# First stage of an attention and feed-forward kernel: V, Q and K units regrouped, weights reordered, first x tiles loaded as single transfers

## The chip, the cores and the metric

The kernel runs on the eight cores of one Trainium2 chip, each core with its own 8192 rows of x and no exchange between cores. The metric is device time in microseconds of the slowest core.

## What is computed

One layer of attention and feed-forward, each wrapped in layer norms and a residual:

```python
x = x + _layernorm(_L0_attn_ref(_layernorm(x), Wqkv, bqkv, Wo, bo))
x = x + _layernorm(_L0_ffn_ref(_layernorm(x), w1, b1, w2, b2))
...
# attention: per token, over the batch dimension (8 rows of n, 16 heads of 64)
qkv = x @ Wqkv.T + bqkv
energy = jnp.einsum('nqhd,nkhd->nhqk', q, k)
out = jnp.einsum('nhql,nlhd->nqhd', softmax(energy / sqrt(e)), v) ; out @ Wo.T + bo
# feed-forward: two linear layers with 1-bit weights and 8-bit activations, gelu between
```

x has 65536 rows of 1024, Wqkv is 3072 x 1024, w1 is 4096 x 1024 and w2 1024 x 4096. This case is about the first hundred microseconds of the attention part.

## The kernel before

A core's 8192 rows are 64 tiles T of 128 rows; four tiles make a stage (512 rows). The attention part is a loop over 64 slots s (plus a tail), and every engine has a program of its own, written out by hand, with semaphores between them. In slot s TensorE (`tensor_prog`) does the scores of tile s-4 (L416), the attention product of tile s-5, the transposes of tile s+4 (`turn`, 8 matmuls, L368) and six projection units of 8 matmuls of 128x512 each: four units of `proj_qk` (L389: 128 columns of Q or K for the 512 rows of the stage) and two of `proj_v` (L400: 512 columns of V for one tile). A unit fills one of three PSUM banks of `pj`; `bank_free` waits until the unit three before has been copied out. Over the four slots of a stage this makes Q and K (units k = 0 to 15) and V of its four tiles.

The weights `wq` come as six chunks of 512 columns (`load_wq`, L311, GpSimd's queue, with a cast from float32 to bfloat16): chunks 0 and 1 are Q, 2 and 3 are K, 4 and 5 are V. The order is 0, 4, 5, 1, 2, 3; in the first stage slot i needs chunk i for its Q or K units, and slot 0 needs 4 and 5 as well.

SyncE's queue (`sync_prog`) brings x tiles 0 to 3 (L216), each in two transfers of 64 rows, whose access pattern has the dimensions 8 x 8 x 1024 (`x_pair`), then an identity, two biases, tiles 4 to 7 (L238, each as soon as the buffer of tile T-4 has been normalised, semaphore `tNm`); after that it writes V of each tile to a scratch in HBM (`write_v`, L199) and reads it back in another layout (`read_v`, L207). Tiles from 8 on come over GpSimd's queue (`load_x`, L308).

VectorE (`vector_prog`) makes the statistics of a tile (`ln_stats`, L695 to L698), GpSimd the reciprocal root (`rstd`, L301 and L303), VectorE the normalised tile `tn` (`ln_norm`, L705); it also copies V units out (`evac_v`, L715) and does the softmax. In front of the slots it takes the statistics of tiles 0 to 3, then normalises 0 to 3, then has tiles 4 and 5. `vn` has two buffers, so V of tile T is copied out after the write of tile T-2 has landed.

ScalarE (`scalar_prog`) copies transposed tiles out (`evac_t`, L595) and Q and K units (`evac_qk`, two instructions, L547 and L548); from slot 3 on it also prepares the feed-forward weights, three pieces a slot (`prep`). Piece 0 stands in slot 3 right behind the copy of its first unit: it issues the first two loads of `wst` (L556), waits for the first, and takes an absolute sum (L569). The scores of tile 0, at the head of slot 4, wait until all 16 Q and K units of the first stage have been copied out (`qkE` at 16).

Of the kernel before, what the change touches and what calls it, by code (L numbers as in the profile page):

```python
# [14 lines left out]
ACT = mybir.ActivationFunctionType  # L15
# [4 lines left out]
NST = 16  # L20
MEAN_SLOT = 25
LAG_V, LAG_S, LAG_O = 2, 4, 5


class Own:
# [13 lines left out]
def build_program(nst=NST, mean_slot=MEAN_SLOT):  # L39
    s_len = 512 * nst  # L40
    nt = 4 * nst
# [7 lines left out]
    dx = ext("x", [s_len, E])  # L49
# [19 lines left out]
    with ExitStack() as ctx:  # L69
# [108 lines left out]
        def fills_to(it):  # L178
            return min(max(it + 1, 0), nt)

        def w_src(q):
            if q < 32:
                return dw1[128 * (q // 4):128 * (q // 4) + 128, 1024 * (q % 4):1024 * (q % 4) + 1024]
            r0 = 256 * ((q - 32) // 2) + q % 2
            return dw2[r0:r0 + 255:2, :]
# [8 lines left out]

        def sync_prog(sp):
            def write_v(T):
                sp.wait_ge(SM["vE"], 2 * T + 2)
                for l in range(2):
                    sp.dma_start(out=vscr[T, l], in_=vn[T % 2][l:128:2, :]  # L199
                                 ).then_inc(SM["vW%d" % (T % 2)], 16)  # L200
# [10 lines left out]
                sp.wait_ge(SM["oE"], 4 * hb + 4)  # L211
                sp.dma_start(out=oscr[hb], in_=oT[hb % 2][:]).then_inc(SM["oF"], 16)

            for T in range(4):
                for p in range(2):
                    sp.dma_start(out=xs[T][64 * p:64 * p + 64, :], in_=x_pair(T)[p]).then_inc(SM["xF%d" % T], 16)  # L216
            sp.dma_start(out=idb[:], in_=did).then_inc(SM["idL"], 16)
            sp.dma_start(out=bqk[:], in_=dbqk).then_inc(SM["cL"], 16)
            sp.dma_start(out=bvb[:], in_=dbv.partition_broadcast(128)).then_inc(SM["cL"], 16)
            def rows(t, j):  # L220
# [11 lines left out]
                    sp.wait_ge(SM["zE"], j - 1)  # L232
                sp.dma_start(out=xb[j % 2][:], in_=rows(dx, j)).then_inc(SM["xbL%d" % (j % 2)], 16)

            for T in range(4, 8):
                sp.wait_ge(SM["tNm"], T - 3)
                for p in range(2):
                    sp.dma_start(out=xs[T - 4][64 * p:64 * p + 64, :], in_=x_pair(T)[p]).then_inc(SM["xF%d" % (T - 4)], 16)  # L238
            sp.dma_start(out=idh[:], in_=dih).then_inc(SM["ihL"], 16)
            for s in range(nt + LAG_O):  # L240
                if 1 <= s <= nt:
                    write_v(s - 1)
                if 0 <= s - LAG_V < nt:
                    read_v(s - LAG_V)
                if s >= LAG_O + 4 and (s - LAG_O) % 4 == 0:
                    flush_o((s - LAG_O) // 4 - 1)
                if s == nt - 1:
                    sp.wait_ge(SM["w8S0"], 16 * 32)
                    sp.wait_ge(SM["w8S1"], 16 * 32)
                    sp.dma_start(out=bob[:], in_=dbo.partition_broadcast(128)).then_inc(SM["boL"], 16)  # L250
                    sp.wait_ge(SM["oF"], 16)
                    load_o(0)
                    load_xb(0)
# [40 lines left out]
        def pool_prog(g):  # L294
# [17 lines left out]
                            in_=dwq[:, 512 * c:512 * c + 512].rearrange("(a p) f -> p a f", p=128)  # L312
                            ).then_inc(SM["wqL%d" % c], 16)

            for c in (0, 4, 5, 1, 2, 3):
                load_wq(c)
            for T in range(4):
                rstd(T)
# [43 lines left out]
        def tensor_prog(t):  # L362
# [8 lines left out]
            def bank_free(n):  # L371
                if n >= 3:
                    s, u = divmod(n - 3, 6)
                    if u < 4:
                        t.wait_ge(SM["qkE"], 4 * s + u + 1)
                    else:
                        t.wait_ge(SM["vE"], 2 * s + u - 3)

            def proj_qk(s, u):
                st, i = divmod(s, 4)  # L380
                k = 4 * i + u
                n = 6 * s + u
                if k == 0:
                    t.wait_ge(SM["tE"], 4 * st + 4)
                if st == 0 and u == 0:
                    t.wait_ge(SM["wqL%d" % i], 16)
                bank_free(n)
                for et in range(8):
                    ins = t.matmul(pj[:, n % 3, :], wq[:, et, 128 * k:128 * k + 128],  # L389
                                   tT[st % 2][:, et, :], start=(et == 0), stop=(et == 7))  # L390
                ins.then_inc(SM["pjR"], 1)

            def proj_v(s, half):
                st, i = divmod(s, 4)
                n = 6 * s + 4 + half
# [58 lines left out]
                fill[0] += 1  # L454

            t.wait_ge(SM["idL"], 16)
            for T in range(4):
                turn(T)
            for s in range(nt + LAG_O):
                if 0 <= s - LAG_S < nt:  # L460
                    scores(s - LAG_S)
                if s < nt:
# [68 lines left out]
        def scalar_prog(s):  # L531
            own = Own(s, SM["sO"])

            def evac_qk(sl, u):
                st, i = divmod(sl, 4)
                k = 4 * i + u
                n = 6 * sl + u
                s.wait_ge(SM["pjR"], n + 1)
                if n == 0:
# [51 lines left out]
            def evac_t(T):  # L591
                s.wait_ge(SM["tX"], T + 1)
                if T >= 8 and T % 4 == 0:
                    s.wait_ge(SM["pjR"], 24 * (T // 4 - 1))
                s.activation(tT[(T // 4) % 2][:, :, 128 * (T % 4):128 * (T % 4) + 128], pX[:],  # L595
                             ACT.Copy).then_inc(SM["tE"], 1)

            fill = [0]

# [81 lines left out]
        def vector_prog(v):  # L681
# [7 lines left out]
            def ln_stats(T):  # L689
                i = T % 4  # L690
                if T < 8:
                    v.wait_ge(SM["xF%d" % i], 32 * (T // 4 + 1))
                else:
                    v.wait_ge(SM["xL%d" % i], 32 * (T // 4 - 1))
                own.done(v.bn_stats(bnx[:, i, 0:6], xs[i][:, 0:512]))  # L695
# [10 lines left out]
                                ALU.subtract, ALU.mult).then_inc(SM["tNm"], 1)  # L706

            def evac_v(T, half):
                n = 6 * T + 4 + half
# [154 lines left out]

            for T in range(4):
                ln_stats(T)
            for T in range(4):
                ln_norm(T)
            ln_stats(4)
            ln_norm(4)  # L870
            ln_stats(5)
            for s in range(nt + LAG_O):
# [9 lines left out]
                if 1 <= s <= nt:  # L882
                    evac_v(s - 1, 1)
                if 0 <= s - LAG_S < nt:
                    soft_a(s - LAG_S)
# [96 lines left out]
```

## Time and profile before

| what | us |
|---|---|
| median of three runs | 3102.87 |
| lowest and highest run | 3044.84, 3112.92 |
| the profiled execution | 3043.79 |
| span of its slowest core (core 2), first to last instruction | 3042.2 |
| spans of all eight cores | 3026.7 to 3042.2 |

The profiled execution is the one that every duration here comes from. The span lies 1.6 us below its time. A busy share is the part of the span in which an engine works; the granted clock is that of TensorE as a share of full speed.

### The profile page before, as it was taken

How to read it: one execution, taken by the hardware profiler on the slowest of the kernel's cores; microseconds unless marked ns; L12 is line 12 of the kernel's file. 1: busy time of each engine (PE TensorE's matmuls, PEld its weight loads, DVE VectorE, ACT ScalarE, POOL GpSimd, SP SyncE). 2: the span in 40 equal slices, each digit the busy share in tenths (PEclk: the TensorE clock that was granted, in tenths of full speed). 3: DMA queues.
4: the chain of work that ended last, by engine and by line, in shares of the span. 5: the costliest groups of instructions: out<-in, count | busy, mean ns of one | idle time of the engine just before them, and what ended most of it. 6: DMA issues, size and time to landing. Idle time of an engine off the chain costs nothing.

```text
span 3042.2 us, 55373 instructions; the slowest of 8 cores (3026.7 to 3042.2 us)
## 1 busy us (share of the span) xinstructions
PE 2830.7 (93%) x18246; PEld 1500.1 (49%) x18434; DVE 2586.0 (85%) x4096; ACT 1639.1 (54%) x1942; POOL 514.8 (17%) x1088
## 2 busy tenths in 40 slices
PE   3999999999868999999999999999999999999996
PEld 1444444444434555555555555555555555555553
DVE  2688788888678999999999999999999899999984
ACT  2788798999764344344444444434434434434432
POOL 2111111111001111211211211211111111121110
PEclk9999999999979999999999999999999999999998
DMA  9798877777773222222222222222222222222212
GB/s 164 193 230 230 214 186 199 196 206 189 173 223 84 66 75 78 65 77 77 66 76 74 70 74 74 72 72 77 72 70 76 74 68 74 79 66 76 74 44 55
DMA packets 332380, 335.13 MB, mean 110 GB/s; under 512 B 231872, under 2 KB 246208, under 8 KB 329664
## 3 DMA queue, kind: packets, MB, share of 16 engines
q1 hardware_dynamic: 280720, 217.74, 27.0%
q10 hardware_dynamic: 27648, 75.51, 9.0%
q0 software_dynamic: 23728, 38.32, 5.9%
q8 instruction: 151, 2.47, 0.4%
q14 instruction: 133, 1.09, 0.1%
HBM read 197.21 MB, written 75.50 MB: 90 GB/s over the span
## 4 chain that ended last, share of the span: by engine, by line
DVE 47%; PE 27%; issue 16%; ACT 5%; DMA 2%; DVEq 2%; SPq 0%; POOL 0%; another core or an unknown queue 0%; ACTq 0%; POOLq 0%
PE pj L389 14%; DVE gsq L862 7%; PE pj L400 7%; DVE gm L838 5%; DVE hb L833 5%; DVE gq L855 5%; DVE sv L807 3%; DVE zb L795 2%; DVE fb L785 2%; DVE fb L762 2%; DVE yb L774 2%; PE pF L519 1%; DVE bnz L800 1%; ACT gT L610 1%; ACT hb L666 1%
## 5 line engine op out<-in xcount | busy, mean ns | idle before, releaser
L505 PE MATMUL pH<-w,uT 128*128 128x512 fp8e4 x4096 | 972.3, 381 | 73.7 <-DVE hb L833 64.5
L519 PE MATMUL pF<-w,gT 128*128 128x512 fp8e4 x4096 | 969.7, 380 | 12.4 <-ACT gT L610 10.4
L666 ACT ACTIVATE hb<-hb 128x512 f32<-128x512 f32 x512 | 320.1, 625 | 1159.2 <-DVE hb L833 1159.2
L519 PEld LDWEIGHTS pF<-w,gT 128*128 128x128 bf16 x4096 | 586.8, 143 | 337.6 <-issue 19.7
L505 PEld LDWEIGHTS pH<-w,uT 128*128 128x128 bf16 x4096 | 392.8, 98 | 570.4 <-issue 134.2
L389 PE MATMUL pj<-tT,wq 128*128 128x512 bf16 x1929 | 463.1, 384 | 26.8 <-issue 13.1
L833 DVE SCALAR_TENSOR_TENSOR hb<-pH,two,b1b 128x512 f32<-128x512 f32 x512 | 379.4, 741 | 21.9 <-PE pH L505 14.7
L838 DVE TENSOR_REDUCE gm<-hb 128x1 f32<-128x512 f32 x512 | 346.3, 676 | 35.0 <-ACT hb L666 34.7
L389 PEld LDWEIGHTS pj<-tT,wq 128*128 128x128 bf16 x2048 | 189.6, 99 | 226.2 <-issue 24.1
L610 ACT ACTIVATE gT<-gT,mmag 128x1024 bf16<-128x1024 f16 x256 | 290.3, 1134 | 17.0 <-DMA gT<-gsq 17.0
L400 PE MATMUL pj<-wq,tT 128*128 128x512 bf16 x1019 | 235.9, 384 | 11.9 <-DMA wq<-wqT 7.6
L862 DVE STREAM_TRANSPOSE gsq<-gq 128x2048 f32<-128x2048 f32 x64 | 238.2, 3722 | 0.4 <-DVE gq L855 0.4
L679 ACT ACTIVATE gsq<-hb 128x4096 bf16<-128x4096 f32 x64 | 230.8, 3606 | 0.0
L440 PE MATMUL pY<-wo,ol 128*128 128x512 bf16 x960 | 219.1, 381 | 3.9 <-DVE sc L725 0.3
L742 DVE STREAM_TRANSPOSE pT<-pn 32x512 bf16<-32x512 bf16 x256 | 179.9, 703 | 14.4 <-DVE pn L736 11.7
L358 POOL TENSOR_SCALAR pts<-two 128x1 f32<-128x1 f32 x64 | 12.3, 193 | 927.1 <-ACT gsq L679 927.1
L400 PEld LDWEIGHTS pj<-wq,tT 128*128 128x128 bf16 x1024 | 100.7, 99 | 136.8 <-issue 21.1
L855 DVE TENSOR_SCALAR gq<-hb,sv 128x4096 f16<-128x4096 f32 x64 | 150.6, 2353 | 11.6 <-DVE sv L851 11.5
L715 DVE TENSOR_TENSOR vn<-pj,bvb 128x512 bf16<-128x512 f32 x128 | 88.3, 691 | 81.1 <-PE pj L400 80.5
L440 PEld LDWEIGHTS pY<-wo,ol 128*128 128x128 bf16 x1024 | 97.9, 98 | 107.9 <-issue 2.6
L341 POOL TENSOR_TENSOR two<-pts,nhalf 128x1 f32<-128x1 f32 x64 | 138.7, 2167 | 9.8 <-POOL pts L339 0.4
L343 POOL TENSOR_SCALAR pts<-mvz 128x1 f32<-128x1 f32 x64 | 14.3, 223 | 705.9 <-DVE mvz L803 705.9
(97 smaller groups left out, 2899.7 us busy)
## 6 DMA issues: line engine op xcount, KB each, us to landing
gT<-gsq SPq DMA_DIRECT2D x1024, 64.0 KB, 2.0
wst<-w1T ACTq DMA_DIRECT2D x64, 512.0 KB, 6.6
wst<-w2T ACTq DMA_DIRECT2D x64, 512.0 KB, 6.6
xb<-x SPq DMA_DIRECT2D x64, 512.0 KB
out<-fb SPq DMA_DIRECT2D x64, 512.0 KB
xs<-x POOLq DMA_DIRECT2D x112, 256.0 KB, 7.0
vscr<-vn SPq DMA_DIRECT2D x128, 128.0 KB, 6.7
vh<-vscr SPq DMA_DIRECT2D x128, 128.0 KB, 7.1
```

The source lines that it names most:

```text
L389: ins = t.matmul(pj[:, n % 3, :], wq[:, et, 128 * k:128 * k + 128], tT[st % 2][:, et, :], start=(et == 0), stop=(et == 7))
L400: ins = t.matmul(pj[:, n % 3, :], tT[st % 2][:, et, 128 * i:128 * i + 128], wq[:, et, 2 * E + 512 * half:2 * E + 512 * half + 512], start= ...
L440: ins = t.matmul(pY[:, 512 * half:512 * half + 512], ol[y % 3][:, et, :], wo[:, et, 512 * half:512 * half + 512], start=(et == 0), stop=(e ...
L505: ins = t.matmul(pH[:, n % 3, :], uT[b % 2][:, et, :], w1[:, et, 512 * ch:512 * ch + 512], start=(et == 0), stop=(et == 7))
L519: ins = t.matmul(pF[:, 512 * half:512 * half + 512], gT[c % 2][:, :, kt], w2[:, kt, 512 * half:512 * half + 512], start=(kt == 0), stop=(k ...
L610: s.activation(part, part.bitcast(F16), ACT.Identity, bias=mmag[:, 0:1]).then_inc(SM["gQ"], 1)
L666: s.activation(hb[:, 512 * c:512 * c + 512], hb[:, 512 * c:512 * c + 512], ACT.Gelu).then_inc(SM["gE"], 1)
L679: s.activation(gsq[:], hb[:], ACT.Square, accum_out=ssg[b % 2][:]).then_inc(SM["sQ"], 1)
L833: v.scalar_tensor_tensor(hb[:, 512 * c:512 * c + 512], pH[:, n % 3, :], k1[b % 2][:, 0:1], b1b[:, 512 * c:512 * c + 512], ALU.mult, ALU.ad ...
L838: own.done(v.tensor_reduce(gm[:, c:c + 1], hb[:, 512 * c:512 * c + 512], AX, ALU.max, apply_absolute_value=True))
L855: v.tensor_scalar(gq[:], hb[:], gca[:, 0:1], MAGIC, ALU.mult, ALU.add).then_inc(SM["gR"], 1)
L862: v.transpose(gsq[:].bitcast(F32).rearrange("p (b t k) -> p k b t", b=4, t=32), gq[:].bitcast(F32).rearrange("p (k b i) -> p k b i", b=4, ...
```

## The change

In the first stage alone (slots 0 to 3) the order is another one. TensorE does all V units first, in the order of the list `V_FIRST` (tile, half): both V units of tiles 0 and 1 half by half, then those of tiles 2 and 3; then in four groups the Q and K units of slot s with the transposes of tile s+4 between the second and the third. The function `unit` gives each unit its place in the row of banks, and `bank_free` waits by it. The weights are loaded V first (4, 5, 0, 1, 2, 3). Tiles 0 to 7 come as one transfer each, with the dimensions 16 x 8 x 1024; the rows then lie in another order in the tile, so for these tiles `evac_t` copies in two instructions that put them back. SyncE issues the identity behind tile 0, and tile T+4 behind the write of V of tile T. VectorE does statistics and norm tile by tile, then the eight V copies, then tiles 4 to 8. From slot 4 on everything is as before.

```diff
+V_FIRST = [(0, 0), (1, 0), (0, 1), (1, 1), (2, 0), (2, 1), (3, 0), (3, 1)]
...
+        def unit(s, u):
+            if s >= 4:
+                return 6 * s + u
+            return 8 + 4 * s + u if u < 4 else V_FIRST.index((s, u - 4))
+
+        def v_done(T):
+            return 2 * T + 2 if T >= 4 else V_FIRST.index((T, 1)) + 1
...
+            def load_x16(T):
+                sp.dma_start(out=xs[T % 4][:], in_=dx[128 * T:128 * T + 128, :].rearrange("(r c) e -> c r e", r=8)
+                             ).then_inc(SM["xF%d" % (T % 4)], 16)
+            load_x16(0)
             sp.dma_start(out=idb[:], in_=did).then_inc(SM["idL"], 16)
+            for T in range(1, 4):
+                load_x16(T)
...
-            for T in range(4, 8):
-                sp.wait_ge(SM["tNm"], T - 3)
-                for p in range(2):
-                    sp.dma_start(out=xs[T - 4][64 * p:64 * p + 64, :], in_=x_pair(T)[p]).then_inc(SM["xF%d" % (T - 4)], 16)
+            for T in range(4):
+                write_v(T)
+                sp.wait_ge(SM["tNm"], T + 1)
+                load_x16(T + 4)
...
-            for c in (0, 4, 5, 1, 2, 3):
+            for c in (4, 5, 0, 1, 2, 3):
                 load_wq(c)
...
+                    if n - 3 < 8:
+                        t.wait_ge(SM["vE"], n - 2)
+                    elif n - 3 < 24:
+                        t.wait_ge(SM["qkE"], n - 10)
...
-            for T in range(4):
-                turn(T)
-            for s in range(nt + LAG_O):
+            for T, half in V_FIRST:
+                if half == 0 and T == 0:
+                    turn(0)
+                    turn(1)
+                elif half == 0 and T == 2:
+                    turn(2)
+                    turn(3)
+                proj_v(T, half)
+            for s in range(4):
+                proj_qk(s, 0)
+                proj_qk(s, 1)
+                turn(s + 4)
+                proj_qk(s, 2)
+                proj_qk(s, 3)
+            for s in range(4, nt + LAG_O):
...
+                for p in range(2):
+                    ins = s.activation(dst[:, :, 64 * p:64 * p + 64].rearrange("q a (c r) -> q a c r", r=8),
+                                       pX[:].rearrange("q a (c p r) -> q a p c r", p=2, r=8)[:, :, p],
+                                       ACT.Copy)
...
             for T in range(4):
                 ln_stats(T)
-            for T in range(4):
                 ln_norm(T)
-            ln_stats(4)
-            ln_norm(4)
-            ln_stats(5)
+            for T, half in V_FIRST:
+                evac_v(T, half)
+            for T in range(4, 9):
+                ln_stats(T)
+                ln_norm(T)
+            ln_stats(9)
```

On TensorE, at the head of its program, these are the rows before (`pX` takes transposes, `pj<-tT,wq` are Q and K units, `pj<-wq,tT` V units, and x counts matmuls):

```order
L368 MATMUL pX<-idb,tn 128x128 x32
L389 MATMUL pj<-tT,wq 128x512 x16
L368 MATMUL pX<-idb,tn 128x128 x8
L389 MATMUL pj<-tT,wq 128x512 x16
L400 MATMUL pj<-wq,tT 128x512 x16
L389 MATMUL pj<-tT,wq 128x512 x16
```

and these the rows of the changed kernel, up to its third group of Q and K units:

```order
L381 MATMUL pX<-idb,tn 128x128 x16
L419 MATMUL pj<-wq,tT 128x512 x32
L381 MATMUL pX<-idb,tn 128x128 x16
L419 MATMUL pj<-wq,tT 128x512 x32
L406 MATMUL pj<-tT,wq 128x512 x16
L381 MATMUL pX<-idb,tn 128x128 x8
L406 MATMUL pj<-tT,wq 128x512 x32
```

The eight V units (64 matmuls) have moved ahead of all Q and K units, and the transposes of tiles 2 and 3 behind the first four of them.

On SyncE's queue, from its start, these are the rows before (`xs` is an x tile, `vscr` the scratch for V):

```order
L216 DMA xs<-x 64x1x1024 x8
L217 DMA idb<-ident 128x128
L218 DMA bqk_sb<-bqk 128x16
L219 DMA bvb<-bv 128x1024
L238 DMA xs<-x 64x1x1024 x8
L239 DMA idh<-ident 128x128
L199 DMA vscr<-vn 64x1024 x4
```

and these of the changed kernel:

```order
L224 DMA xs<-x 128x1x1024
L228 DMA idb<-ident 128x128
L224 DMA xs<-x 128x1x1024 x3
L231 DMA bqk_sb<-bqk 128x16
L232 DMA bvb<-bv 128x1024
L208 DMA vscr<-vn 64x1024 x2
L224 DMA xs<-x 128x1x1024
```

Tile 4 has moved behind the first write of V, and so on in turn up to tile 7.

On VectorE, from the statistics of the fourth tile on, these are the rows before:

```order
L698 BN_AGGR mvx<-bnx 128x2
L705 TENSOR_SCALAR tn<-xs,mvx,rsx 128x1024 x4
L695 BN_STATS bnx<-xs 128x6
L696 BN_STATS bnx<-xs 128x6
L698 BN_AGGR mvx<-bnx 128x2
```

and these of the changed kernel:

```order
L736 BN_AGGR mvx<-bnx 128x2
L743 TENSOR_SCALAR tn<-xs,mvx,rsx 128x1024
L753 TENSOR_TENSOR vn<-pj,bvb 128x512 x8
L733 BN_STATS bnx<-xs 128x6
L734 BN_STATS bnx<-xs 128x6
```

The eight V copies now stand between the norm of tile 3 and the statistics of tile 4.

## Rows read from the trace of the kernel before

**Rows 1.** The page's head and its busy times by engine.

```profile
span 3042.2 us, 55373 instructions; the slowest of 8 cores (3026.7 to 3042.2 us)
PE 2830.7 (93%) x18246; PEld 1500.1 (49%) x18434; DVE 2586.0 (85%) x4096; ACT 1639.1 (54%) x1942; POOL 514.8 (17%) x1088
```

**Rows 2.** Chain of waits, first 130 us: start, length, what ended it.

```profile
5.93 22.52 DMA xs<-x
...
31.63 11.41 DMA xs<-x
...
52.87 7.36 another core or an unknown queue
...
64.04 1.97 another core or an unknown queue
...
92.56 6.23 DMA wst<-w1T
```

**Rows 3.** Timeline, 0 to 42 us: start, length, engine, line.

```profile
9.32 0.69 DVE L695 BATCH_NORM_STATS2 bnx<-xs 128x6 f32<-128x512 f32 x1 [5.83 <-DMA xs<-x]
...
28.55 0.69 DVE L695 BATCH_NORM_STATS2 bnx<-xs 128x6 f32<-128x512 f32 x1 [4.56 <-DMA xs<-x]
...
31.01 1.01 PE L368 MATMUL pX<-idb,tn 128*128 128x128 bf16 x8 [31.01 <-DVE tn L705]
...
40.23 1.02 ACT L595 ACTIVATE tT<-pX 128x1024 bf16<-128x1024 bf16 x1 [1.25 <-PE pX L368]
...
41.51 5.01 PE L389 MATMUL pj<-tT,wq 128*128 128x512 bf16 x16 [1.37 <-ACT tT L595]
```

**Rows 4.** DMA view, 16 to 28 us: packets, MB, share of 16 engines.

```profile
q0 software_dynamic: 1261, 1.27, 70.9%
q1 hardware_dynamic: 353, 1.03, 43.3%
```

**Rows 5.** The tile wq, 0 to 200 us: its six loads, TensorE's waits, landing.

```profile
L311 POOL DMA_DIRECT2D wq<-wqT x6: 893/907/1127, 1.6 to 6.2; - x6
...
  DMA wq<-wqT: 9.8, 2
...
DMA to landing us min/median/max: 26.6/59.1/71.6
```

**Rows 6.** Timeline, 43 to 73 us.

```profile
43.13 0.69 DVE L695 BATCH_NORM_STATS2 bnx<-xs 128x6 f32<-128x512 f32 x1 [6.63 <-DMA xs<-x]
...
46.01 0.81 DVE L705 TENSOR_SCALAR tn<-xs,mvx,rsx 128x1024 bf16<-128x1024 f32 x1 [1.28 <-POOL rsx L303]
...
60.47 3.57 PE L400 MATMUL pj<-wq,tT 128*128 128x512 bf16 x8 [7.60 <-DMA wq<-wqT]
...
66.25 6.28 PE L389 MATMUL pj<-tT,wq 128*128 128x512 bf16 x16 [2.21 <-DMA wq<-wqT]
...
72.37 0.61 PE L368 MATMUL pX<-idb,tn 128*128 128x128 bf16 x8
```

**Rows 7.** Windows of 5 us; after the engines' busy times: granted clock, DMA share, GB/s.

```profile
50.00:55.00 5.00, 2.87 (x14) 1.07 (x11) 2.16 (x4) 2.28 (x4) 2.02 (x4) 1.00 1.01 117
...
60.00:65.00 5.00, 3.57 (x8) 1.02 (x8) 1.18 (x3) 0.00 (x0) 1.80 (x4) 0.50 0.79 146
65.00:70.00 5.00, 3.75 (x9) 1.35 (x10) 1.96 (x4) 0.08 (x1) 1.97 (x4) 0.50 0.75 153
```

**Rows 8.** Timeline, 76 to 131 us.

```profile
76.27 3.62 PE L400 MATMUL pj<-wq,tT 128*128 128x512 bf16 x16
...
98.88 1.06 ACT L569 ACTIVATE wr<-wst 128x1024 bf16<-128x1024 f32 x1 [4.96 <-DMA wst<-w1T]
...
103.91 0.69 ACT L547 ACTIVATE kT<-pj,bqk_sb 64x512 bf16<-64x512 f32 x1
104.55 0.69 DVE L715 TENSOR_TENSOR vn<-pj,bvb 128x512 bf16<-128x512 f32 x1 [10.83 <-PE pj L400]
104.61 0.69 ACT L548 ACTIVATE kT<-pj,bqk_sb 64x512 bf16<-64x512 f32 x1
...
106.81 0.66 PE L416 MATMUL pS<-kT,qT 72*32 72x32 bf16 x64
...
118.37 0.66 PE L416 MATMUL pS<-kT,qT 72*32 72x32 bf16 x64
```

**Rows 9.** The tile vscr (writes and reads of V), 0 to 130 us: landing.

```profile
DMA to landing us min/median/max: 2.0/5.8/12.3
```

More of the change, by code:

```diff
@@ L196, in write_v @@
             def write_v(T):
-                sp.wait_ge(SM["vE"], 2 * T + 2)
+                sp.wait_ge(SM["vE"], v_done(T))
                 for l in range(2):
@@ L233, in load_xb @@
                 sp.dma_start(out=xb[j % 2][:], in_=rows(dx, j)).then_inc(SM["xbL%d" % (j % 2)], 16)
-            for T in range(4, 8):
-                sp.wait_ge(SM["tNm"], T - 3)
-                for p in range(2):
-                    sp.dma_start(out=xs[T - 4][64 * p:64 * p + 64, :], in_=x_pair(T)[p]).then_inc(SM["xF%d" % (T - 4)], 16)
+            for T in range(4):
+                write_v(T)
+                sp.wait_ge(SM["tNm"], T + 1)
+                load_x16(T + 4)
             sp.dma_start(out=idh[:], in_=dih).then_inc(SM["ihL"], 16)
             for s in range(nt + LAG_O):
-                if 1 <= s <= nt:
+                if 5 <= s <= nt:
                     write_v(s - 1)
@@ L373, in bank_free @@
                     s, u = divmod(n - 3, 6)
-                    if u < 4:
+                    if n - 3 < 8:
+                        t.wait_ge(SM["vE"], n - 2)
+                    elif n - 3 < 24:
+                        t.wait_ge(SM["qkE"], n - 10)
+                    elif u < 4:
                         t.wait_ge(SM["qkE"], 4 * s + u + 1)
@@ L381, in proj_qk @@
                 k = 4 * i + u
-                n = 6 * s + u
+                n = unit(s, u)
                 if k == 0:
@@ L394, in proj_v @@
                 st, i = divmod(s, 4)
-                n = 6 * s + 4 + half
+                n = unit(s, 4 + half)
+                if st == 0:
+                    t.wait_ge(SM["tE"], s + 1)
                 if s == 0:
@@ L536, in evac_qk @@
                 k = 4 * i + u
-                n = 6 * sl + u
+                n = unit(sl, u)
                 s.wait_ge(SM["pjR"], n + 1)
-                if n == 0:
+                if sl == 0 and u == 0:
                     s.wait_ge(SM["cL"], 32)
@@ L594, in evac_t @@
                     s.wait_ge(SM["pjR"], 24 * (T // 4 - 1))
-                s.activation(tT[(T // 4) % 2][:, :, 128 * (T % 4):128 * (T % 4) + 128], pX[:],
-                             ACT.Copy).then_inc(SM["tE"], 1)
+                dst = tT[(T // 4) % 2][:, :, 128 * (T % 4):128 * (T % 4) + 128]
+                if T >= 8:
+                    s.activation(dst, pX[:], ACT.Copy).then_inc(SM["tE"], 1)
+                    return
+                for p in range(2):
+                    ins = s.activation(dst[:, :, 64 * p:64 * p + 64].rearrange("q a (c r) -> q a c r", r=8),
+                                       pX[:].rearrange("q a (c p r) -> q a p c r", p=2, r=8)[:, :, p],
+                                       ACT.Copy)
+                ins.then_inc(SM["tE"], 1)
             fill = [0]
@@ L691, in ln_stats @@
                 if T < 8:
-                    v.wait_ge(SM["xF%d" % i], 32 * (T // 4 + 1))
+                    v.wait_ge(SM["xF%d" % i], 16 * (T // 4 + 1))
                 else:
@@ L708, in evac_v @@
             def evac_v(T, half):
-                n = 6 * T + 4 + half
+                n = unit(T, 4 + half)
                 v.wait_ge(SM["pjR"], n + 1)
@@ L866, in vector_prog @@
                 ln_stats(T)
-            for T in range(4):
                 ln_norm(T)
-            ln_stats(4)
-            ln_norm(4)
-            ln_stats(5)
-            for s in range(nt + LAG_O):
+            for T, half in V_FIRST:
[4 more added lines that the diff above has]
+            ln_stats(9)
+            for s in range(4, nt + LAG_O):
                 if s == mean_slot:
@@ L881, in vector_prog @@
                     v.reciprocal(wsc[:], wmean[:]).then_inc(SM["mS"], 1)
-                if 1 <= s <= nt:
+                if 5 <= s <= nt:
                     evac_v(s - 1, 1)
```

1 line of the change is left out of this document (removed).

## The prediction

> **What bounds the kernel now.** I read the head of the page first. TensorE is busy for 2830.7 of 3042.2 us [rows 1], so over the whole span only 7% is left, and the question is how much of it lies in the stretch that the change touches. The chain of waits of the first 130 us shows that: it is made of transfers until 66 us. 22.5 us wait for the first four x tiles, 11.4 for tile 4, 7.4 and 2.0 for two pieces named "unknown queue", and later 6.2 for the first feed-forward weight [rows 2]. The timeline and the view of the tile wq say what the two are: TensorE waits 9.8 us for weight chunks, 7.60 at 60.47 (chunk 5) and 2.21 at 66.25 (chunk 1) [rows 5, 6]. TensorE's first projection starts at 41.51 [rows 3], the scores of tile 0, at the head of slot 4, at 106.81, those of tile 1 at 118.37 [rows 8]. From slot 4 on the order is the old one, so **the whole effect is read at one point: when the scores of tile 0 start.** I found no wait behind it on a fixed time, so what is gained or lost there I carry to the end.
>
> **The x transfers.** Statistics of tile 0 start at 9.32, those of tile 3 at 28.55 [rows 3], so a tile takes (28.55 - 9.32) / 3 = 6.4 us. Between 16 and 28 us the weight queue q0 moves 1261 packets, 0.709 x 16 x 12 us / 1261 = 108 ns each, and the x queue q1 353 [rows 4]. Engines that serve both in turn pass one packet of each, so 353 of the 1261 went beside x packets. The other 908 took 908 x 0.108 = 98 us, which over 12 us is 8.2 engines with no x at all. So x runs on half of the engines, as many as its pattern has in its first dimension (8). With 16 there I take half the time, 3.2 us a tile. Tile 0 then lands at 9.3 - 3.2 = 6.1 and tile 3 at 15.7.
>
> Statistics, root and norm of one tile, done alone, take 43.13 to 46.82 = 3.7 us [rows 6]. VectorE now does them tile by tile: tile 3 is normalised at 6.1 + 4 x 3.7 = 20.9, against 37 before.
>
> **The weights.** Chunks 5 and 1 land when the two waits end, at 60.2 and 66.0 [rows 2]; the last load, issued at 6.2, lands 71.6 us later, at 77.8 [rows 5]. Free of x a chunk takes 5.9 us (two in 11.8). Six are 35.4. From a start at about 3, 77.8 - 3 - 35.4 = 39.4 us went to the slower half's other work: eight x tiles and a bias as large as one, 4.4 us each, so 2.2 each over 16 engines. Chunk 4 lands at 3 + 5.9 + 5 x 2.2 = 20, chunk 5 at 26. Then tiles 4 to 7 and the V writes (half a tile each) come in between, one pair a chunk, 5.9 + 2.2 + 1.1 = 9.2: chunks 0, 1, 2, 3 at 35, 44, 53, 62.
>
> **TensorE's way to slot 4.** A unit takes 3.57 us at the low clock (60.47, granted 0.50) and 1.81 at full (two in 3.62) [rows 6 to 8].
> - Two V units with chunk 4 from 20, at the low clock: to 27. Two with chunk 5, one of them still slow: 32.5. Transposes of tiles 2 and 3 with ScalarE's copies between them: 35.5. Four V units: 43. VectorE's last V copy (0.69) ends at 44.
> - Here is the price of the new order. Statistics of tile 4 are queued behind that last copy, so tile 4 is normalised at 47.7. Q and K units of slot 0 start at 43 (chunk 0 has been there since 35), two are done at 46.6, the transposes wait until 47.7, and slot 0 ends at 52.
> - A slot of four units and 0.6 of transposes is 7.8 us; ScalarE's copies for it, 4 x 1.40 + 1.4, are 7.0 [rows 8] and lie beside it. Slots 1 and 2: 60 and 67.5, with chunks 1 and 2 early enough. The first unit of slot 3 ends at 69.5.
> - Now ScalarE decides: copy of that unit 1.5 (71), wait for the first feed-forward weight 6.2 [rows 2] (77), absolute sum 1.2, three more unit copies and a tile copy, 5.6: 84. The scores start then. Before, the same chain ended at 105.3 (copy at 104.61), with V units of slot 3 beside it until 106.8 [rows 8]; now TensorE has nothing beside it and idles some 7 us.
> - Behind such a gap TensorE starts at the low clock: after the wait at 60.47, 24 matmuls took 9.85 us where full clock needs 5.4 [rows 6, 8]. I add 2 us, as a shorter gap at 98 us was there before too.
>
> Scores at **86 against 106.8: 21 us less.** From the profiled execution, 3043.79 - 21 = **3023 us**. That execution stands with the lowest of the runs shown (3044.84), 59 us under their median of 3102.87.
>
> **What I could not read, from both sides.**
> - The two-part copy of a transposed tile: the old one takes 1.02 [rows 3]; two of a Q or K copy's length (0.69) would be 1.4. For tiles 0 to 7 that is 0 to 8 x 0.4 = 3 us; I take 0 but for the last, as the copies lie beside weight waits or TensorE's slot. If that cover goes, the 3 us come on top.
> - The V write now gates: V of tile 2 is copied out only after the write of tile 0 has landed, and the writes share SyncE's queue with tiles 4 and 5. A landing took 2.0 to 12.3 us [rows 9]. I take 3, near the short end, since the queues are even now; at 12.3 VectorE's last copy, and all after it, is 8 us later.
> - The first feed-forward weight: 6.2 here. With no mask or x transfer beside it 4 seems the least, with more of them 9: -2 to +3.
> - Clock: 0 (the gap costs what the old one did) to 5.
>
> Added up one-sidedly, scores between 78 and 100, so the forecast's own range is 3014 to 3037.
>
> **Rival 1: the x transfers were on all engines already**, or one transfer of 128 rows is no quicker for another reason, so the weights land as before, the third at 60, the last at 78. Then Q and K start at 60; slot 3's first unit ends at 60 + 3 x 7.8 + 1.8 = 85, scores at 101.5: 5 us gained, **3038**. The Trainium skill, "DMA: Bandwidth & Descriptors", Rules for kernel authors, says just this of two transfers to halves of the partitions: both halves use all sixteen engines, so joining them would only save issue time. By that rule this rival would hold. The trace speaks against it here: 8.2 engines without x [rows 4]. For it speaks that at 50 to 55 us the engines were full (1.01) at only 117 GB/s [rows 7], so something other than the split slowed packets there. Chance 0.14.
>
> **Rival 2, slower than before: TensorE stays at the low clock through the whole first stage.** The new order breaks its work into bursts between waits. At 60 to 70 us the clock stood at 0.50, that is 1.2 GHz, while it worked in bursts of 3.57 and 3.75 us [rows 7]. All units at 3.57: 20 + 21 units x 3.57 + eight sets of transposes at 1.0 [rows 3] = 103, then ScalarE's 14.5 and the slow start: 120, which is 13 us late, **3057**. It decides from about 12 slow units of the 24 (each 1.8 us over). Against it: from 72 us on, with units back to back, full speed came back within one slot [rows 6, 8]. The Trainium skill names this pattern in "TensorE: Matmul & The Clock Gate", HAM oscillation; no run here shows it for a whole stage yet. Chance 0.05.
>
> **Rival 3: the gain is given back.** Slot 4 starts earlier, but tiles 8 to 11 and the masks stand behind all weights on GpSimd's queue; if tile 8 lands after 85, or masks do, the scores or the transposes of slot 4 wait for them. By my times the weights are through at 62 and four masks and tile 8 need some 10 more. If this holds, half is lost: **3033**. Chance 0.08.
>
> **How the numbers follow.** Forecast 0.73, rivals 0.14, 0.05, 0.08. Faster or slower by over 2% (61 us, about what a measurement of this kernel can tell from no change) needs more than any case gives: the 61 would put the scores at 46, before the last chunks can land. The runs shown of one kernel differ by 68 us, though, so a comparison of few runs may come out on either side: faster 0.07, same 0.89, slower 0.04. The low end of the range, 3008, is the forecast's with some more for quicker weights. The high end takes in rivals 1 to 3 and a median that stands as far above the sum as that of before does: 3023 + 59 = 3082, so 3086.
>
> **What would show it.** Right: statistics of tiles 0 to 3 some 3.7 us apart and done by 21; first V unit near 20; no wait of TensorE for weights after 45; a wait of TensorE near 47 for tile 4's norm; a wait of ScalarE near 71 for the feed-forward weight; scores at 82 to 90, and from there the same slots of about 12 us. Wrong: x tiles still 6.4 us apart (rival 1), granted clock 0.5 between 45 and 70 (rival 2), TensorE or VectorE waiting for tile 8 or the masks after 80 (rival 3), or V copies that wait for the writes.

## The result, and the profile after

Thirteen runs of each kernel: a median of 3034.56 us against 3046.57, and a ratio of 0.9974 with a 95% interval of 0.9962 to 0.9985. By the ratio that is 8 us less, where 21 were forecast; the two medians, which are of all thirteen runs, lie 12 apart. The ratios and the table below leave out runs and cores that a lower clock made longer, but four ratios still count one such run, and by the medians of the counted runs these four are 0.9987 (two masks late), 0.9970 (weight issued early), 0.9944 (reads, preparation, V buffers) and 0.9978 (x transfers only, preparation later).

The page of the changed kernel begins:

```profile
span 3036.8 us, 55569 instructions; the slowest of 8 cores (3013.7 to 3036.8 us)
## 1 busy us (share of the span) xinstructions
PE 2848.3 (94%) x18434; PEld 1499.6 (49%) x18434; DVE 2586.3 (85%) x4096; ACT 1639.7 (54%) x1950; POOL 513.3 (17%) x1088
```

The shares hardly moved, so the first 130 us have to be read. This is the timeline of the slowest core, core 3 (start, length, engine, line, and in brackets the idle time before and what ended it; L435 are the scores of tiles 0, 1 and 2):

```profile
7.01 0.69 DVE L733 BATCH_NORM_STATS2 bnx<-xs 128x6 f32<-128x512 f32 x1 [3.52 <-DMA xs<-x]
...
12.03 0.69 DVE L733 BATCH_NORM_STATS2 bnx<-xs 128x6 f32<-128x512 f32 x1 [1.36 <-DMA xs<-x]
...
13.20 1.09 ACT L631 ACTIVATE tT<-pX 128x512 bf16<-128x512 bf16 x2
...
19.34 0.68 DVE L733 BATCH_NORM_STATS2 bnx<-xs 128x6 f32<-128x512 f32 x1
...
22.20 0.81 DVE L743 TENSOR_SCALAR tn<-xs,mvx,rsx 128x1024 bf16<-128x1024 f32 x1 [1.27 <-POOL rsx L316]
...
24.46 4.93 PE L419 MATMUL pj<-wq,tT 128*128 128x512 bf16 x16 [7.55 <-DMA wq<-wqT]
...
41.83 1.29 DVE L753 TENSOR_TENSOR vn<-pj,bvb 128x512 bf16<-128x512 f32 x2 [6.71 <-DMA vscr<-vn]
...
47.36 1.29 DVE L753 TENSOR_TENSOR vn<-pj,bvb 128x512 bf16<-128x512 f32 x2 [4.25 <-DMA vscr<-vn]
...
51.44 0.81 DVE L743 TENSOR_SCALAR tn<-xs,mvx,rsx 128x1024 bf16<-128x1024 f32 x1 [1.28 <-POOL rsx L316]
...
73.87 5.30 PE L406 MATMUL pj<-tT,wq 128*128 128x512 bf16 x16 [2.61 <-DMA wq<-wqT]
...
76.56 4.45 ACTq L587 DMA_DIRECT2D wst<-w1T  x1
...
88.31 1.06 ACT L600 ACTIVATE wr<-wst 128x1024 bf16<-128x1024 f32 x1 [10.40 <-DMA wst<-w1T]
...
95.03 0.69 PE L435 MATMUL pS<-kT,qT 72*32 72x32 bf16 x64 [11.96 <-ACT kT L579]
...
108.44 0.66 PE L435 MATMUL pS<-kT,qT 72*32 72x32 bf16 x64
...
120.62 0.66 PE L435 MATMUL pS<-kT,qT 72*32 72x32 bf16 x64
```

The head came out nearly as forecast. Tile 3 is normalised at 23.0 (37 before), the first V unit starts at 24.5; before, the first projection of any kind started at 41.5 [rows 3]. From there it slips. V copies wait 6.7 and 4.3 us for the V writes, chunk 3 of the weights comes at 73.6, and ScalarE waits 10.4 us for the first feed-forward weight. The scores of tile 0 start at 95.0, not at 86.

The chain of waits names the same three transfers in order of time (start, length, what; the "unknown queue" ends where chunk 3 lands):

```profile
36.85 10.41 DMA vscr<-vn
...
71.27 2.37 another core or an unknown queue
...
76.56 11.66 DMA wst<-w1T
```

Before, the last of these was 6.23 long [rows 2].

What was gained at the scores of tile 2 is carried to the end, as the prediction took for granted: in the mean over the cores they start at 121.0 instead of 128.6, 7.6 us earlier, and those of tile 40 at 591.4 instead of 599.0, again 7.6.

### The profile page after: what moved, and what is told of

It reads as the page before. It is cut to its first block, busy times and chain, and to the rows that moved or that the text cites. A ratio compares the mean times of both kernels' runs of the same rounds, so it can differ in the third digit from the quotient of the medians.

```text
span 3036.8 us, 55569 instructions; the slowest of 8 cores (3013.7 to 3036.8 us)
## 1 busy us (share of the span) xinstructions
PE 2848.3 (94%) x18434; PEld 1499.6 (49%) x18434; DVE 2586.3 (85%) x4096; ACT 1639.7 (54%) x1950; POOL 513.3 (17%) x1088
## 3 DMA queue, kind: packets, MB, share of 16 engines
q14 instruction: 133, 1.09, 0.1%
## 4 chain that ended last, share of the span: by engine, by line
DVE 47%; PE 26%; issue 16%; ACT 6%; DMA 3%; DVEq 2%; SPq 0%; POOL 0%; ACTq 0%; another core or an unknown queue 0%; POOLq 0%
PE pj L406 14%; DVE gsq L900 7%; PE pj L419 6%; DVE gm L876 5%; DVE hb L871 5%; DVE gq L893 5%; DVE sv L845 3%; DVE zb L833 2%; DVE fb L823 2%; DVE fb L800 2%; DVE yb L812 2%; ACT gT L648 1%; DVE bnz L838 1%; PE pF L550 1%; PE pH L536 1%
## 5 line engine op out<-in xcount | busy, mean ns | idle before, releaser
L536 PE MATMUL pH<-w,uT 128*128 128x512 fp8e4 x4096 | 972.4, 381 | 73.6 <-DVE hb L871 64.2
L406 PE MATMUL pj<-tT,wq 128*128 128x512 bf16 x2048 | 480.6, 384 | 13.8 <-ACT kT L579 6.0
L419 PE MATMUL pj<-wq,tT 128*128 128x512 bf16 x1024 | 236.5, 384 | 13.4 <-DMA wq<-wqT 8.9
L459 PE MATMUL pY<-wo,ol 128*128 128x512 bf16 x1024 | 233.2, 381 | 0.0
L780 DVE STREAM_TRANSPOSE pT<-pn 32x512 bf16<-32x512 bf16 x256 | 179.9, 703 | 14.4 <-DVE pn L774 11.7
L893 DVE TENSOR_SCALAR gq<-hb,sv 128x4096 f16<-128x4096 f32 x64 | 150.6, 2353 | 11.6 <-DVE sv L889 11.5
```

The costliest lines, as they stand in the source:

```text
L459: ins = t.matmul(pY[:, 512 * half:512 * half + 512], ol[y % 3][:, et, :], wo[:, et, 512 * half:512 * half + 512], start=(et == 0), stop=(e ...
L536: ins = t.matmul(pH[:, n % 3, :], uT[b % 2][:, et, :], w1[:, et, 512 * ch:512 * ch + 512], start=(et == 0), stop=(et == 7))
L893: v.tensor_scalar(gq[:], hb[:], gca[:, 0:1], MAGIC, ALU.mult, ALU.add).then_inc(SM["gR"], 1)
```

## The experiments

In the table, times are means over the cores of a profile, each read from that core's trace; a ratio is to the kernel before, on the same chip, and the last four kernels were run with it on another chip than the first eight experiments. "First weight" is the time from issue to landing of the first feed-forward weight; "slot 6" is the start of the scores of tile 2.

| kernel | chunk 3 lands | first weight | scores of tile 0 | slot 6 | ratio (95%) |
|---|---|---|---|---|---|
| before | 77.2 | 5.6 | 104.5 | 128.6 | 1 |
| changed | 71.7 | 12.0 | 93.5 | 121.0 | 0.9974 (0.9962 to 0.9985) |
| reads of V late (cores 4 to 7) | 68.7 | 14.5 | 92.7 | 119.6 | 0.9972 (0.9960 to 0.9983) |
| two masks late | 70.1 | 8.6 | 88.7 | 121.6 | 1.0001 (0.9966 to 1.0036) |
| weight issued early (cores 2 to 7) | 71.9 | 18.7 | 90.0 | 117.8 | 0.9974 (0.9956 to 0.9992) |
| order only, x in pairs | 76.8 | 10.7 | 100.0 | 127.3 | 0.9991 (0.9978 to 1.0005) |
| preparation later | 72.0 | 7.5 | 82.8 | 110.5 | 0.9944 (0.9925 to 0.9964) |
| four V buffers | 72.4 | 13.6 | 95.8 | 124.3 | 0.9982 (0.9971 to 0.9993) |
| x transfers only, old order | 66.3 | 10.0 | 91.9 | 118.6 | 0.9964 (0.9930 to 0.9998) |
| reads, preparation, V buffers (cores 0 to 3) | 68.3 | 8.8 | 77.8 | 102.6 | 0.9959 (0.9932 to 0.9986) |
| before, preparation later | 75.7 | 4.9 | 98.6 | 122.3 | 0.9991 (0.9980 to 1.0003) |
| x transfers only, preparation later | 66.2 | 4.9 | 91.6 | 115.4 | 0.9987 (0.9968 to 1.0005) |
| masks from SBUF, preparation later | 70.7 | 8.8 | 81.3 | 107.2 | 0.9943 (0.9923 to 0.9963) |
| preparation, masks, reads | 67.5 | 6.0 | 78.3 | 104.1 | 0.9937 (0.9920 to 0.9954) |

**Reads of V late.** In the changed kernel SyncE issues the first reads of V from 51.5 on, as soon as it is through with the x tiles; before, the first stood at 82. They move in packets of 128 bytes.

```diff
+                if s == LAG_V:
+                    sp.wait_ge(SM["qkE"], 16)
                 if 0 <= s - LAG_V < nt:
                     read_v(s - LAG_V)
```

> The changed kernel with the reads of V of tiles 0 to 2 held back until all Q and K units of the first stage are copied out. Theory 1 (the early reads, thousands of small packets that each take a turn on an engine, delay chunk 3 of the weights, tile 8 and the first feed-forward weight): chunk 3 lands near 67 instead of 73.6 us, the first feed-forward weight within 8 us of its issue instead of 11.7, and the scores of tile 0 start near 88 on the slowest core instead of 95.0; time some 5 us below the changed kernel. Rival (the four mask transfers, whose packets take 0.9 to 1.1 us, are the ones that block the engines there): chunk 3 and the scores stay within 2 us of the changed kernel, 72 to 75 and 93 to 97.

Chunk 3 landed 3 us earlier, half of what theory 1 asked for, but the first weight took even longer, and scores and time stayed. The weight was issued at 71.4 instead of 74.7 in the mean and landed at 85.9 instead of 86.7. The reads cost chunk 3 some time and are not what sets the scores. On core 4 of this run:

```profile
67.26 8.92 ACTq L589 DMA_DIRECT2D wst<-w1T  x1
...
84.56 1.06 ACT L602 ACTIVATE wr<-wst 128x1024 bf16<-128x1024 f32 x1 [15.96 <-DMA wst<-w1T]
```

The load could be issued 8 us earlier (67.3 against 75.4 on the same core of the changed kernel), it took 8.92 us to issue (6.08 there), and ScalarE's wait took the gain.

**Two masks late.**

```diff
+            masks(0, "mskL")
             for T in range(4, nt):
                 rstd(T)
+                if T == 9:
+                    masks(1, "msk1")
...
+                if T == 4:
+                    t.wait_ge(SM["msk1"], 32)
```

> The changed kernel with two of the four mask transfers (those for the buffers of the second stage) issued behind the root of tile 9 instead of with the others. Theory 2 (masks block the engines): between 65 and 76 us half of the slow 4096-byte packets are gone, 3 to 4 us a engine; chunk 3 lands near 70, scores near 91. Theory 1 (the reads block): chunk 3 and scores stay, 72 to 75 and 93 to 97.

Here the first weight came in 8.6 us instead of 12.0, and scores at 88.7, somewhat better than theory 2 said. So masks are a good part of what held that load. But slot 6 started no earlier than in the changed kernel (121.6 against 121.0). The timeline of core 3 shows why:

```profile
81.74 1.06 ACT L607 ACTIVATE wr<-wst 128x1024 bf16<-128x1024 f32 x1 [11.03 <-DMA wst<-w1T]
...
96.35 1.06 ACT L607 ACTIVATE wr<-wst 128x1024 bf16<-128x1024 f32 x1 [6.94 <-DMA wst<-w1T]
```

A later weight piece now waits 6.9 us, until 96.35, beside the masks that were put off (landed at 90.3 and 93.9 here). On this core, what had been won at the scores went back to ScalarE's next wait.

**Weight issued early.**

```diff
-                if q == 0:
-                    load_w(0)
-                    load_w(1)
...
+                    if u == 0 and sl == 2:
+                        load_w(0)
+                        load_w(1)
```

> The changed kernel with ScalarE's first two feed-forward weight loads issued a slot earlier (behind the first unit of slot 2, near 66 us), the rest of its order untouched. If ScalarE's 10.4 us wait for the first weight is what the scores wait for in the end: that wait falls under 4 us, scores near 88, time some 5 us below the changed kernel. Rival (the DMA engines are full anyway, so the megabyte put ahead only pushes chunk 3, the masks and tile 8 back by as much): chunk 3 lands at 76 or later, scores at 93 or later.

Neither side was right. The load took 18.7 us instead of 12.0, so ten microseconds of head start gave 3.5 at the scores and 3.2 at slot 6; chunk 3 was not pushed back. The ratio is that of the changed kernel, but its interval, 0.9956 to 0.9992, is too wide to deny such a gain, and the trace shows one: the scores of tile 40 start at 586.0 in the mean, 5.4 us earlier than in the changed kernel. Issuing early helped here by about half of the head start.

**Order only, x in pairs.**

```diff
             def load_x16(T):
-                sp.dma_start(out=xs[T % 4][:], in_=dx[128 * T:128 * T + 128, :].rearrange("(r c) e -> c r e", r=8)
-                             ).then_inc(SM["xF%d" % (T % 4)], 16)
+                for p in range(2):
+                    sp.dma_start(out=xs[T % 4][64 * p:64 * p + 64, :], in_=x_pair(T)[p]).then_inc(SM["xF%d" % (T % 4)], 16)
...
```

> The new order of units and weights alone: tiles 0 to 7 are loaded in the two transfers of 64 rows as before, with the one-part copy. If the spread of the x transfers over all engines carries the gain (my prediction's first step): tiles 6.4 us apart, the first chunk lands at 27 or later, the slow half of the engines delivers the last chunk at 77 or later, and the scores start at 101 or later, a time within 4 us of the kernel before. Rival (the order alone carries it): scores at 97 or earlier, a time like that of the changed kernel.

Tiles 0 to 3 are 6.6 us apart again, chunk 3 lands as in the kernel before (76.8 against 77.2), and the interval takes in 1. These are the first and the last of the four starts, on its slowest core:

```profile
9.74 0.69 DVE L733 BATCH_NORM_STATS2 bnx<-xs 128x6 f32<-128x512 f32 x1 [6.25 <-DMA xs<-x]
...
29.55 0.69 DVE L733 BATCH_NORM_STATS2 bnx<-xs 128x6 f32<-128x512 f32 x1 [2.83 <-DMA xs<-x]
```

The order alone brings at most a few microseconds.

**Preparation later.**

```diff
...
-                    return min(64, 3 * max(sl - 3, 0))
+                    return min(64, 3 * max(sl - 4, 0))
...
                 for q in todo:
                     prep(q)
+                if sl == 3:
+                    load_w(0)
+                    load_w(1)
```

> The changed kernel with the preparation of the feed-forward weights begun a slot later (in slot 4; its first two loads are issued behind the last copy of slot 3, and the last of the 64 sums come four in slot 24 instead of three). Theory 3 (in the changed kernel the scores of tile 0 wait in the end for ScalarE, and ScalarE for the first feed-forward weight, 11.7 us from issue): with no such wait the scores start near 84 on the slowest core, set by chunk 3 of the weights (73.6) and the four units and copies behind it, and slot 6 starts near 112 instead of 121; time 6 to 9 us below the changed kernel. Rival (all that transfers is bound by the engines until 110 us, so whatever is taken from the front waits behind it): the scores start earlier, but slot 6 still starts at 119 or later, and the time is that of the changed kernel.

Theory 3 holds: scores at 82.8 in the mean, slot 6 at 110.5, and 17 us below the kernel before. On core 3:

```profile
73.19 5.30 PE L406 MATMUL pj<-tT,wq 128*128 128x512 bf16 x16 [2.48 <-DMA wq<-wqT]
...
82.53 0.86 ACTq L587 DMA_DIRECT2D wst<-w1T  x2
...
84.15 0.66 PE L435 MATMUL pS<-kT,qT 72*32 72x32 bf16 x64 [1.77 <-ACT kT L579]
...
93.08 1.06 ACT L597 ACTIVATE wr<-wst 128x1024 bf16<-128x1024 f32 x1
```

The chain from chunk 3 to the scores is 11 us instead of 21, and the first sum at 93.08 has no wait ahead of it. The scores of tile 40 start at 583.5, 7.9 us earlier than in the changed kernel.

**Four V buffers.**

```diff
+        spare = oT[1][:].rearrange("p a b c -> p (a b c)")
+        vbuf += [spare[:, 0:1024], spare[:, 1024:2048]]
...
-                if half == 0 and T >= 2:
+                if half == 0 and T >= 4:
                     v.wait_ge(SM["vW%d" % (T % 2)], 32 * (T // 2))
...
```

> The changed kernel with four buffers for V in the first stage (two of them in an output buffer that is idle then), so that no V copy waits for a write to land; reads of V wait for both writes of their pair. If the wait on the V writes is part of the loss: VectorE's waits of 6.7 and 4.3 us for the writes go, its last V copy ends near 44 instead of 48.7, tile 4 is normalised 4 us earlier, and the scores start 3 to 5 us earlier, near 91. Rival (chunk 3 of the weights and the first feed-forward weight set the scores anyway): the copies are earlier, the scores are not, 93 to 97.

The rival holds: no V copy waits for a write, and the scores are no earlier. What this wait costs is covered by the wait for later chunks.

**x transfers only, old order.** The kernel before, with `load_x16` for tiles 0 to 7 and the two-part copy.

```diff
+            for T in range(4):
+                load_x16(T)
...
-                for p in range(2):
-                    sp.dma_start(out=xs[T - 4][64 * p:64 * p + 64, :], in_=x_pair(T)[p]).then_inc(SM["xF%d" % (T - 4)], 16)
+                load_x16(T)
...
```

> The kernel before with only the x loads changed: tiles 0 to 7 as one transfer each and the two-part copy, the old order of units and weights. By my prediction's first step the tiles come 3 us apart, the second half of the engines no longer lags, and the last weight chunk lands near 62 to 70 instead of 78; the waits for chunks 5 and 1 at 60 and 66 go, and the scores start near 92 to 96. If the order is what makes use of it, the scores start at 100 or later.

It does what the whole change does (ratio 0.9964), with chunk 3 at 66. What ends here instead is on the chain of waits of its slowest core:

```profile
34.35 45.29 DMA xs<-x
```

This is tile 8, which stands behind weights and masks on GpSimd's queue. In the old order VectorE takes its statistics, at 79.7, ahead of the V copies of slot 2, so these start at 81.3 only.

**Reads, preparation and V buffers together.** The three edits above in one kernel.

> The changed kernel with three edits together: reads of V of tiles 0 to 2 held back until the Q and K copies of the first stage are done, preparation of the feed-forward weights begun a slot later, four V buffers. If the three waits are what separates the changed kernel from my forecast: the scores start at 82 or earlier, slot 6 at 110 or earlier, and the time is 10 us or more below the changed kernel. If the transfer engines bound the whole stretch: scores earlier, slot 6 at 118 or later, time within 4 us of the changed kernel.

Scores at 77.8 and slot 6 at 102.6, so the transfer engines do not bound the stretch by themselves. In time neither case is met: the ratio's interval takes in that of the later preparation alone, so the lead of 8 us over it at slot 6 is not shown to reach the end, and where it goes was not followed.

**The same late preparation on the kernel before**, as a control.

```diff
-                if q == 0:
-                    load_w(0)
-                    load_w(1)
...
-                    return min(64, 3 * max(sl - 3, 0))
+                    return min(64, 3 * max(sl - 4, 0))
...
+                if sl == 3:
+                    load_w(0)
+                    load_w(1)
```

> The kernel before with nothing changed but the feed-forward weight preparation begun a slot later (as in the run of the changed kernel with the same edit, which took 0.9944 of the kernel before). Theory: before the change ScalarE's wait for that weight was 4 to 5 us and partly beside V units, so this alone is worth 3 to 5 us, a ratio of 0.998 to 0.999, and the change itself then brings 12 us or more on top of it. Rival: the later preparation is the whole gain whatever stands in front of it: a ratio of 0.995 or less.

0.9991: 3 us, with an interval that takes in 1, against 9 us that the same edit is worth in the changed kernel (0.9974 to 0.9944). Slot 6 is 6.3 us earlier, of which 3.1 are left at tile 40's scores: in the later preparation four of the 64 sums stand in slot 24, and from the scores of tile 21 to those of tile 22 it takes 15.0 us in the mean here (15.4 in the changed kernel with the same edit), where both kernels without it take 13.4.

**x transfers only, with the later preparation.** The old order with `load_x16`, and the edit just shown.

> The kernel before with the x loads of the change and the later preparation, but the old order of units and weights. If the order of the change is what lets the stretch end early once ScalarE no longer waits: slower than the same with the new order (ratio 0.9944), at 0.996 or more, with V copies held by tile 8's late landing near 77 us. If the order is worth nothing: 0.9945 or less.

Slot 6 at 115.4, 5 us behind the same with the new order (110.5), and tile 40's scores at 589.1, 5.6 behind (583.5). The ratio is 0.9987, and its interval just clears that of 0.9944, which was measured on another chip. So the order has a worth once ScalarE no longer waits; with the wait there, slot 6 is no earlier with it (121.0) than without (118.6).

**Masks from SBUF.**

```diff
+            sp.dma_start(out=msk[:, 0, :], in_=dqm).then_inc(SM["mskS"], 16)
+            sp.dma_start(out=msk[:, 1, :], in_=dkm).then_inc(SM["mskS"], 16)
...
-                            in_=src[:, None, :].broadcast_to([8, 64, 128])).then_inc(SM["mskL"], 16)
+                            in_=msk[:, src, None, :].broadcast_to([8, 64, 128])).then_inc(SM["mskL"], 16)
```

> The changed kernel with the later preparation, and the four mask transfers read from a small tile in SBUF instead of HBM, all else the same. If the 0.9 to 1.1 us of a 4096-byte mask packet come from all cores reading the same few rows of HBM: packets near 0.3 us, masks landed by 74 instead of 79.7 (mean of the cores), tile 8 by 77 instead of 82. If they come from the writes to eight partitions: unchanged within 2 us.

The masks landed at 79.8 in the mean, against 79.7 with the later preparation alone. Between 65 and 75 us the weight queue of this run and of the changed kernel, each on its slowest core, read (packets, MB, share of 16 engines):

```profile
q0 software_dynamic: 459, 0.69, 92.8%
```

```profile
q0 software_dynamic: 404, 0.66, 97.8%
```

That is 0.928 x 16 x 10 us / 459 = 323 ns a packet here and 387 there, over all packets of the queue, the last ones of chunk 3 and the first of tile 8 among them. Its packets of 4096 bytes alone, masks and tile 8, took 0.90 us here and 0.97 there in the mean; packets of the same size that brought x took 0.25 between 7 and 15 us in the changed kernel. Reading the same rows of HBM is not what makes the masks slow. That it is the write to eight partitions was not tried by itself.

**Preparation, masks and reads.** The later preparation, the reads held back, and the second stage's masks behind tile 12.

```diff
+                if s == LAG_V:
+                    sp.wait_ge(SM["qkE"], 16)
...
+                if T == 12:
+                    masks(1, "msk1")
...
+                if T == 4:
+                    t.wait_ge(SM["msk1"], 32)
...
+                    return min(64, 3 * max(sl - 4, 0))
...
```

> The changed kernel with the later preparation, the early reads of V held back, and the two masks of the second stage put behind the root of tile 12. If masks and reads only moved the waits because ScalarE's chain of weight pieces came next, then with that chain later they count: scores near 77 (mean of the cores; 82.8 with the later preparation alone), slot 6 at 107 or earlier, ratio to the kernel before 0.993 or less. Otherwise 0.994 to 0.996.

Scores at 78.3, slot 6 at 104.1, ratio 0.9937: 19 us below the kernel before, the lowest ratio of all, though its interval overlaps that of the later preparation alone. With ScalarE's chain out of the way the first weight lands in 6.0 us.

## Why the prediction was wrong

The direction and the place were right, and the size was not: 8 us instead of 21. On the slowest core the scores of tile 0 start at 95.0 where I had 86, and 3.4 us more were given back in slots 4 and 5. The measured 3034.56 lies in the range of 3014 to 3037 and beside the 3033 of rival 3, but by luck: the wait that rival 3 named did not come, and the terms that failed are others. Step by step:

- **The x transfers** went as worked out. Between 7 and 15 us the two queues of the changed kernel read

```profile
q1 hardware_dynamic: 381, 1.35, 64.2%
q0 software_dynamic: 462, 0.47, 42.5%
```

  381 packets against 462, nearly one for one, where it was 353 against 1261 between 16 and 28 us before [rows 4]: by this count all engines now serve both. In the same 7 to 15 us the x queue of the kernel before moved 0.72 MB instead of 1.35:

```profile
q1 hardware_dynamic: 338, 0.72, 44.7%
```

  Tiles 0 to 3 come (19.34 - 7.01) / 3 = 4.1 us apart by VectorE's statistics, where I had 3.2 to 3.7, against 6.6 in pairs. Rival 1 falls. The Trainium skill's sentence in "DMA: Bandwidth & Descriptors", Rules for kernel authors, that two transfers to halves of the partitions use all sixteen engines, does not hold for this pattern: two transfers that begin with a dimension of 8 did not by the packet counts, and joined into one with 16 in front the tiles came at 4.1 us instead of 6.6. That it is the dimension and not the joining rests on those counts; a pair with 16 in front was not run. The runs with the order alone (0.9991) and with the x transfers alone (0.9964) show that this part, and not the order, brought the gain. The two-part copy cost next to nothing: 1.09 us against 1.02.
- **The first V chunks** landed at 24.3 and 30.6 rather than 20 and 26. This is small.
- **V writes.** I took 3 us for a landing; the copies waited 6.7 and 4.3, which is within the upper end that I kept. It made tile 4's norm 4.5 us late (52.2 instead of 47.7), but the four-buffer run shows that this cost nothing in the end: it lay beside the wait for weights.
- **Chunk 3** came at 73.6, not 62. I had counted tiles and V writes between the chunks but not the reads of V, which the new order of SyncE's queue issues at 51.5 instead of 82. Of the 11.6 us, 4.3 were there at the first chunk, and holding the reads back brought 3; the rest I did not take apart. TensorE waited 2.6 us for this chunk, after 45, where I had no such wait, and the first unit of slot 3 ended at 76.4 instead of 69.5.
- **The step that failed is ScalarE's**: "wait for the first feed-forward weight 6.2". That number came from a load issued at 92.6, when masks and tile 8 had landed. The change moves it to 76.6, among the masks (landed at 79.0 in the mean), tile 8 and the reads; it took 11.7, above the 9 that I had kept as upper end. So the weight was there at 88.3, where my sum had 77, and from the end of slot 3's first unit to the scores it took 18.6 us instead of 14.5. Of the 9 us that the scores are late against the forecast, the late chunk 3 makes 7 and this wait 4, less the 2 that I had added for the clock. But an earlier chunk 3 alone would have helped little: where it landed 3 us earlier (reads of V late) the weight landed only 0.8 earlier, so it is the weight that sets the scores. With half of the masks put off it took 8.6 us in the mean. The later preparation takes the wait out of the chain: the scores then start at 84.2 on the core shown above, and the time is 17 us below. That is not the forecast come true, since its 86 had 7.4 us of this wait and sum in it; without them it would have been near 79, and chunk 3 is what keeps it from there.
- **What lies behind.** Before, slots 4 and 5 took 11.6 and 12.5 us in the mean, after the change 13.6 and 13.9, so 3.4 of the 11.0 us at the scores were given back; I had allowed 2 for the clock. The windows of the changed kernel show that cost begin (in each row the third figure from the end is the granted clock):

```profile
50.00:55.00 5.00, 2.59 (x19) 1.46 (x19) 2.37 (x5) 2.52 (x5) 1.72 (x5) 1.00 1.11 212
...
75.00:80.00 5.00, 5.00 (x23) 2.16 (x22) 0.00 (x0) 1.37 (x2) 0.00 (x0) 0.66 1.07 167
...
90.00:95.00 5.00, 0.00 (x0) 0.00 (x0) 0.00 (x0) 4.86 (x9) 0.23 (x1) 0.50 1.07 213
95.00:100.00 5.00, 4.87 (x77) 2.26 (x78) 2.27 (x4) 2.87 (x6) 0.00 (x0) 0.62 0.98 203
```

  TensorE had been idle for 12 us, and the clock was at 1.2 GHz when the scores started. It had been low once before, behind the wait for chunk 3 (0.66 from 75 to 80), where two units took 5.30 us instead of 3.62. Waits of ScalarE for the next weight pieces are in it too, as the run with late masks shows.
- **Rival 2** does not hold: between 40 and 75 us the clock was granted in full, bursts or not. **Rival 3** held in part, though by another wait than the one I named: it was the feed-forward weights that waited beside masks and tile 8, not the scores or the transposes.

So with ScalarE's wait gone on both sides the change is worth 11.8 us at slot 6 (110.5 against 122.3), and as it stands 7.6 (121.0 against 128.6): its own timing pushed a load of another stage into the busiest stretch of the transfer engines, which took 4 of them back.

## What to carry to other kernels

When a stage moves forward, price every transfer of the stage behind it at its new time, by what is on the engines then, and not at the price that it had when it came late. Look at the first dimension of a transfer's pattern before its size: with eight in front, half of the engines had no x by the packet counts, while the other half set the pace of all weights. And where a load is slow because the engines are full, moving the work behind it may give more than issuing it early: at tile 40's scores the first gave 7.9 us here, and the second, with ten microseconds of head start, 5.4.

## What was not expected of the hardware

- The issue of a transfer can itself take long: 4.45 and 6.08 us on two cores of the changed kernel and 8.92 in the run with late reads, where later ones on the same queue take 0.33. The DMA share was 1.07 between 75 and 80 us; but it was 1.10 between 85 and 90 too, where an issue took 0.33, so full engines alone do not explain it, and the cause stays open.
- A V write of 256 KB, issued at 33.5 while the weights had the engines alone, let the copy that waits for it go only at 41.8, 8.3 us later, though landings of V's writes and reads were down to 2.0 before [rows 9].
- A mask transfer of 128 KB to eight partitions keeps its slow packets whether it reads from HBM or from SBUF (0.97 and 0.90 us for packets of 4096 bytes, tile 8's among them).
